# Attention scores from stacked 96-row operands laid out through DRAM, in a one-core transformer block

### What does this kernel compute?

```python
q = (x @ Wq.T + bq).reshape(B, S, N_HEADS, D_K)
k = (x @ Wk.T + bk).reshape(B, S, N_HEADS, D_K)
v = (x @ Wv.T + bv).reshape(B, S, N_HEADS, D_K)
scores = jnp.einsum('bqhd,bkhd->bhqk', q, k) * SCALE
scores = jnp.where(mask, scores, jnp.float32(-10000.0))
attn = jax.nn.softmax(scores, axis=-1) + jnp.float32(1e-09)
ctx = jnp.einsum('bhqk,bkhd->bqhd', attn, v).reshape(B, S, D_MODEL)
return ctx @ Wo.T + bo
```

### What was edited?

K and Q are split side by side in slot 9 and written to DRAM with rows permuted (the weights' columns are permuted on the host), so that heads of a pair stand in 32 rows. Six transfers read K back into `kst` (hi, lo, hi in three blocks of 32 rows, each head of the pair in its own columns, zeros between), three read Q into `qst` (hi, hi, lo). One matmul with 96 rows and 256 columns then gives the scores of two heads with all three passes in it. The small operands of two broadcasts (`rT`, `wT`, `pick_r`, `sel_b`) are padded with zeros to 128 rows; `rT` holds its hi and lo parts in one tile, so that its broadcast takes one matmul for each half in place of two.

```diff
@@ sync: the layout
                     sp.wait_ge(k_ready, at(e, KT, KT))
                     if later(e):
+                        sp.wait_ge(kst_ready, at(e - 1, KST, KST))
                         sp.wait_ge(s_done, at(e - 1, STEPS, STEPS))
-                    for j in range(HT):
-                        sp.dma_start(kbd[DK * j:DK * j + DK, :, :, :, j, :].bitcast(F32).rearrange("p c s t n -> p (c s t) n"),
-                                     kT[DK * j:DK * j + DK].rearrange("p c s t n -> p (c s t) n")).then_inc(kbd_ready, 16)
+                    sp.dma_start(k_rows.rearrange("c t p n -> p (c t) n"), kT.rearrange("p c t n -> p (c t) n")).then_inc(k_rows_in, 16)
+                    sp.wait_ge(q_ready, at(e, KT, KT))
+                    if later(e):
+                        sp.wait_ge(qst_ready, at(e - 1, QST, QST))
+                    sp.dma_start(q_rows.rearrange("c t p n -> p (c t) n"),
+                                 qT_both[:].bitcast(F32).rearrange("p c t n -> p (c t) n")).then_inc(q_rows_in, 16)
+
+                    sp.wait_ge(k_rows_in, at(e, 16, 16))
+                    for o in range(2):
+                        for block, part in ((0, 0), (1, 1), (2, 0)):
+                            row = 2 * DK * block + DK * o
+                            sp.dma_start(kst[row:row + DK, o, :, :].bitcast(F32).rearrange("p (t i) n -> p t (i n)", t=KT),
+                                         k_rows[part].rearrange("t (o d i) n -> o d t (i n)", o=2, d=DK)[o]).then_inc(kst_ready, 16)
+                    sp.wait_ge(q_rows_in, at(e, 16, 16))
+                    for block, part in ((0, 0), (1, 0), (2, 1)):
+                        row = 2 * DK * block
+                        sp.dma_start(qst[row:row + 2 * DK].bitcast(F32).rearrange("p (t i) n -> p t (i n)", t=KT),
+                                     q_rows[part].rearrange("t (r i) n -> r t (i n)", r=2 * DK)).then_inc(qst_ready, 16)
@@ tensor: the scores
                 if q == 0:
-                    pe.wait_ge(q_ready, at(a, KT, KT))
-                    pe.wait_ge(kbd_ready, at(a, KBD, KBD))
+                    pe.wait_ge(qst_ready, at(a, QST, QST))
+                    pe.wait_ge(kst_ready, at(a, KST, KST))
...
                 pe.matmul(b_s[q % 2][:], ident_b[:], mask_b[:].unsqueeze(1).broadcast_to([P, 4, P]), start=True, stop=False)
-                t, heads = c // 2, slice(c % 2 * 4, c % 2 * 4 + 4)
-                m = passes(b_s[q % 2][:], [x[:, t, SEQ * s:SEQ * s + SEQ] for x in qT],
-                           [kbd[:, part, s, t, heads, :].rearrange("p j n -> p (j n)") for part in range(2)], start=False)
+                for k in range(2):
+                    m = pe.matmul(b_s[q % 2][:, GT * k:GT * k + GT], qst[0:STACK, 2 * c + k, SEQ * s:SEQ * s + SEQ],
+                                  kst[0:STACK, :, 2 * c + k, SEQ * s:SEQ * s + SEQ], start=False, stop=(k == 1))
@@ tensor: the broadcast of the softmax's reciprocals
                             for kt in range(KT):
-                                for part in range(2):
-                                    m = pe.matmul(b_m[:, GT * kt:GT * kt + GT], pick_r[:, kt, :], rT[part][:],
-                                                  start=(part == 0), stop=(part == 1))
+                                m = pe.matmul(b_m[:, GT * kt:GT * kt + GT], pick_r[:, kt, :], rT[:],
+                                              start=True, stop=True)
```

More of the change, by code:

```diff
@@ L36 @@
 QUADS = HEADS // 4
+PAIRS = HEADS // 2
+STACK = 3 * 2 * DK
 STEPS = GS * QUADS
@@ L51 @@
 ATTN_EPS = 1e-9
+LO_ROW = 32
 PARTS = 3
@@ L116, in build @@
         mask_b = sb("mask_b", [P, P], BF16)
-        pick_r = sb("pick_r", [HEADS, KT, P], F32R)
-        sel_b = sb("sel_b", [PARTS * E, E, P], BF16)
+        pick_r = sb("pick_r", [P, KT, P], F32R)
+        sel_b = sb("sel_b", [P, E, P], BF16)
         eps_col = sb("eps_col", [P, 1])
@@ L156, in build @@
         rs1, rs2, rs3 = (sb(n, [P, GS]) for n in ("rs1", "rs2", "rs3"))
-        zT, qT = pair("zT", [P, KT, GT]), pair("qT", [P, KT, GT])
-        kT = early_view(2, GS, KT, SEQ)
-        kbd = sb("kbd", [P, 2, GS, KT, HT, SEQ], F32R)
+        zT = pair("zT", [P, KT, GT])
+        qT_both = sb("qT", [P, 2, KT, GT], F32R)
+        qT = [qT_both[:, part] for part in range(2)]
+        k_rows = nc.dram_tensor("k_rows", (2, KT, P, GT), F32, kind="Internal").ap()
+        q_rows = nc.dram_tensor("q_rows", (2, KT, P, GT), F32, kind="Internal").ap()
+        kT = early_view(2, KT, GT)
+        kst = sb("kst", [P, 2, PAIRS, GT], F32R)
+        qst = sb("qst", [P, PAIRS, GT], F32R)
         v_s = late_view(GS, D)
@@ L169, in build @@
         pT = [pT_early[:, 0], pT_early[:, 1], pT_late[:, 0], pT_late[:, 1]]
-        rT = pair("rT", [HEADS, GT])
+        rT = sb("rT", [P, GT], F32R)
+        rT_hi_rows, rT_lo_rows = rT[0:HEADS, :], rT[LO_ROW:LO_ROW + HEADS, :]
         cu = early_view(GS, KT * SEQ)
@@ L176, in build @@
         z2T = pair("z2T", [P, KT, GT])
-        lT_or_pick = sb("lT_or_pick", [HEADS, GT])
+        lT_or_pick = sb("lT_or_pick", [P, GT])
         lT, pick_raw = lT_or_pick[0:E, :], lT_or_pick[:].rearrange("p (t n) -> p t n", t=KT)
@@ L187, in build @@
         wparts = sb("wparts", [P, GS, PARTS, E], BF16)
-        wT = sb("wT", [PARTS * E, GT], BF16)
+        wT = sb("wT", [P, GT], BF16)
         wbc = late_view(E, GT)
@@ L211, in build @@
             "stats2", "mean2", "var2", "rstd2", "z_ready", "hb_ready"))
-        z_posed, zT_hi, zT_ready, k_done, k_hi, k_ready, kbd_ready = (sem(n) for n in (
-            "z_posed", "zT_hi", "zT_ready", "k_done", "k_hi", "k_ready", "kbd_ready"))
-        q_done, q_hi, q_ready = (sem(n) for n in ("q_done", "q_hi", "q_ready"))
+        z_posed, zT_hi, zT_ready, k_done, k_hi, k_ready, kst_ready = (sem(n) for n in (
+            "z_posed", "zT_hi", "zT_ready", "k_done", "k_hi", "k_ready", "kst_ready"))
+        q_done, q_hi, q_ready, qst_ready = (sem(n) for n in ("q_done", "q_hi", "q_ready", "qst_ready"))
+        k_rows_in, q_rows_in = sem("k_rows_in"), sem("q_rows_in")
         v_done, v_ready, vpad_ready, vs_done, vs_ready = (sem(n) for n in (
@@ L231, in build @@
         ROUTE = 12
-        KBD = 16 * HT
+        KST, QST = 16 * 6, 16 * 3
         W_LOADS = 16 * 28
@@ L309, in _ @@
             pool.memset(p10[:, :, E + 1:E + 2], -2.0).then_inc(consts, 1)
-            pool.memset(kbd[:].bitcast(F32), 0.0).then_inc(consts, 1)
+            pool.memset(kst[:].bitcast(F32), 0.0).then_inc(consts, 1)
+            pool.memset(rT[:].bitcast(F32), 0.0).then_inc(consts, 1)
+            pool.memset(wT[:].bitcast(F32), 0.0).then_inc(consts, 1)
             pool.wait_ge(w_load, W_LOADS)
@@ L483, in step @@
                         act.wait_ge(r_posed, at(f, 1, 1))
-                        act.activation(rT[0][:], b_m[0:HEADS, 0:GT], ACT.Copy).then_inc(rT_hi, 1)
+                        act.activation(rT_hi_rows, b_m[0:HEADS, 0:GT], ACT.Copy).then_inc(rT_hi, 1)
                     if f is not None and t == 5:
@@ L506, in step @@
                             if later(e):
-                                act.wait_ge(kbd_ready, at(e - 1, KBD, KBD))
+                                act.wait_ge(kst_ready, at(e - 1, KST, KST))
                             for kt in range(KT):
-                                act.activation(kT[:, 0, :, kt, :].bitcast(F32R),
-                                               b_s[1][:, GT * kt:GT * kt + GT].rearrange("p (s n) -> p s n", s=GS),
+                                act.activation(kT[:, 0, kt, :].bitcast(F32R), b_s[1][:, GT * kt:GT * kt + GT],
                                                ACT.Identity, bias=bk_s[:, kt:kt + 1]).then_inc(k_hi, 1)
@@ L513, in step @@
                         act.wait_ge(w_posed, at(f, 1, 1))
-                        act.activation(wT[:], b_m[0:PARTS * E, 0:GT // 2].bitcast(BF16), ACT.Copy).then_inc(wT_ready, 1)
+                        act.activation(wT[0:PARTS * E, :], b_m[0:PARTS * E, 0:GT // 2].bitcast(BF16), ACT.Copy).then_inc(wT_ready, 1)
+                    if e is not None and t == 9:
+                        act.wait_ge(q_done, at(e, 1, 1))
+                        if later(e):
+                            act.wait_ge(qst_ready, at(e - 1, QST, QST))
+                        for kt in range(KT):
+                            act.activation(qT[0][:, kt, :], b_s[0][:, GT * kt:GT * kt + GT], ACT.Identity,
+                                           bias=bq_s[:, kt:kt + 1]).then_inc(q_hi, 1)
                     if a is not None and t == 10:
@@ L520, in step @@
                         act.activation(cu.rearrange("p s n -> p (s n)"), b_ct[:], ACT.Copy).then_inc(cu_ready, 1)
[L521 to L526, removed]
                     if f is not None and 9 <= t < 9 + E // 2:
@@ L588, in _ @@
             dve.wait_ge(range_step, 8)
-            dve.wait_ge(consts, 7)
+            dve.wait_ge(consts, 9)
             dve.wait_ge(cleared, 1)
@@ L743, in step @@
```

(26 more changed lines are left out.)

### Where does the old version spend its time?

The page is one execution under the profiler, slowest core; times in us unless marked ns, Lnnn a source line. Parts: engine busy times, 40 slices in busy tenths (PEclk is TensorE's granted clock), DMA queues, the critical chain, the costliest instruction groups (busy, mean ns, idle before and its releaser), DMA issues.

```text
span 3354.2 us, 79430 instructions
## 1 busy us (share of the span) xinstructions
PE 3009.9 (90%) x25344; PEld 2635.3 (79%) x25344; DVE 2560.8 (76%) x5948; ACT 1789.1 (53%) x6982; POOL 1443.7 (43%) x1939
## 2 busy tenths in 40 slices
PE   0007999999999999999999999999999999999998
PEld 0005888888888888888888888888888888888887
DVE  8976777777777777777777777777777777777774
ACT  1004655555555555555555555555555555555654
POOL 3002544444444444444444444444444444444433
PEclk9998999999999999999999999999999999999999
DMA  8641111101110111011101110111011101110110
GB/s 297 239 153 22 22 27 23 27 19 26 24 26 21 24 23 27 20 24 24 27 21 24 24 26 21 24 24 27 20 24 25 26 20 24 24 27 21 24 20 10
DMA packets 115652, 130.11 MB, mean 39 GB/s; under 512 B 13404, under 2 KB 103660, under 8 KB 115204
## 3 DMA queue, kind: packets, MB, share of 16 engines
q1 hardware_dynamic: 99488, 101.84, 13.3%
q0 software_dynamic: 6144, 16.79, 1.8%
q10 hardware_dynamic: 9572, 5.91, 0.7%
HBM read 74.15 MB, written 16.78 MB: 27 GB/s over the span
## 4 chain that ended last, share of the span: by engine, by line
PE 86%; DVE 6%; issue 4%; ACT 1%; DMA 1%; POOL 0%; SPq 0%; DVEq 0%; POOLq 0%
PE b_g L850 11%; PE b_g L852 9%; PE b_g L851 9%; PE b_pt L883 6%; PE b_s L851 5%; PE b_s L852 5%; PE b_s L850 5%; PE b_y L850 5%; PE b_y L851 4%; PE b_y L852 4%; PE b_ct L898 4%; PE b_s L869 4%; DVE lows L565 3%; PE b_m L1018 3%; PE b_m L850 2%
## 5 line engine op out<-in xcount | busy, mean ns | idle before, releaser
L453 ACT ACTIVATE early<-b_s,nm 128x128 f32<-128x128 f32 x2048 | 723.9, 365 | 363.4 <-DVE nm L647 355.3
L372 POOL TENSOR_TENSOR hh_lo<-late,hh_hi 128x256 fp32r<-128x256 f32 x640 | 472.4, 738 | 715.5 <-ACT hh_hi L466 709.3
L850 PE MATMUL b_g<-z2T_hi,gu_w_hi 128*128 128x256 f32 x2560 | 772.8, 302 | 0.0
L852 PE MATMUL b_g<-z2T_hi,gu_w_lo 128*128 128x256 f32 x2560 | 717.0, 280 | 0.0
L851 PE MATMUL b_g<-z2T_lo,gu_w_hi 128*128 128x256 f32 x2560 | 715.1, 279 | 0.0
L368 POOL TENSOR_TENSOR late<-late 128x256 f32<-128x256 f32 x512 | 388.3, 758 | 654.3 <-ACT late L533 334.3
L691 DVE SCALAR_TENSOR_TENSOR late<-late,b_g 128x256 f32<-128x256 f32 x640 | 268.4, 419 | 409.9 <-ACT late L541 406.7
L850 PEld LDWEIGHTS b_g<-z2T_hi,gu_w_hi 128*128 128x128 f32 x2560 | 485.1, 189 | 75.5 <-issue 62.4
L851 PEld LDWEIGHTS b_g<-z2T_lo,gu_w_hi 128*128 128x128 f32 x2560 | 485.3, 190 | 0.0
L852 PEld LDWEIGHTS b_g<-z2T_hi,gu_w_lo 128*128 128x128 f32 x2560 | 483.5, 189 | 0.0
L453 ACT ACTIVATION_READ_ACCUMULATOR early<-b_s,nm 128x1 f32 x2048 | 415.1, 203 | 0.0
(11 more groups left out here) (150 smaller groups left out, 7381.8 us busy)
## 6 DMA issues: line engine op xcount, KB each, us to landing
early<-in_table SPq DMA_DIRECT2D x58, 866.5 KB, 4.3
kbd<-early SPq DMA_DIRECT2D x512, 64.0 KB, 2.5
out<-late SPq DMA_DIRECT2D x64, 256.0 KB, 2.1
late<-in_table,gi POOLq DMA_INDIRECT x128, 2.9
late<-in_down ACTq DMA_DIRECT2D x1, 1024.0 KB
late<-in_gate ACTq DMA_DIRECT2D x2, 512.0 KB
late<-in_up ACTq DMA_DIRECT2D x2, 512.0 KB
late<-in_wq ACTq DMA_DIRECT2D x1, 256.0 KB
```

The source lines that it names most:

```text
L372: pool.tensor_tensor(hh[1][:, u % HBUF, :], hw[:, u % 2, :], hh[0][:, u % HBUF, :].bitcast(F32), ALU.subtract).then_inc(h_lo, 1)
L453: act.activation(pr[:, q % PRS, j, :], b_s[q % 2][:, SEQ * j:SEQ * j + SEQ], ACT.Exp, bias=nm[:, q, j:j + 1], accum_out=sm[:, s, hd:hd + 1 ...
L850: pe.matmul(dst, lhs[0], rhs[0], start=start, stop=False, **kw)
L852: return pe.matmul(dst, lhs[1], rhs[0], start=False, stop=stop, **kw)
```

### How long did it take before?

| what | value |
|---|---|
| time, median of 3 runs (range) | 3357.21 us (3355.79 to 3358.82) |
| profiled execution: its own time, its span | 3356.05 us, 3354.2 us |
| TensorE busy (PE), share of the span | 3009.9 us, 90% |
| VectorE (DVE), ScalarE (ACT), GpSimd (POOL) busy | 76%, 53%, 43% |
| share of PE in the chain that ended last | 86% |
| mean granted clock of TensorE | 0.994 |
| transfers into `kbd`: count, size, issue to landing | 512, 64 KB each, 2.5 us |
| output stores: count, size, issue to landing | 64, 256 KB each, 2.1 us |
| PE waiting for `kbd` at the mask matmul of a score step | 9.1 us in all, 2 times |
| PE idle ahead of the mask matmul at 1488.62 us, that matmul, a usual one | 2.30 us, 0.60 us, 0.39 us |

### What was predicted before the run?

The prediction took TensorE to bound the kernel: 3357 us, less 256 saved on TensorE, plus 64 for the layout stall and 40 for waits on VectorE, gives 3205 us, between 3105 and 3315.

### Did it help?

Slower: a run takes 8.1% more time than it did.

The changed kernel took 3630.71 us (median of 4 runs, 3625.29 to 3634.53) against 3358.02 us before: a ratio of 1.0812, 95% interval 1.0793 to 1.0831. The change makes the kernel 273 us slower.

A forecast was written before the change was run, and what follows sets the result against it.

The forecast's parts named there:

- The layout: Head of each group: K's DRAM store, nine reads and last landing stall TensorE 0.5 to 2 us, 64 us in all.
- 256 less 40: TensorE saves 241 us in score steps and 15 us in reciprocal broadcasts; waits for VectorE take back 40 us.
- The matmuls: Score steps on TensorE: two 256-column matmuls replace three 512-column passes, 0.94 to 0.47 us a step, 241 us over 512 steps.
- The gain on TensorE: Score steps and reciprocal broadcast: TensorE bounds the kernel, so its shorter work comes off the end, 256 us together.
- 40 us for VectorE: Slots 4 and 5: VectorE busy 3.88 of 4 us, so TensorE waits for it about 0.6 us a group.
- The path to the other side: Group heads: DRAM round trip 4 us longer, stall 5 us, clock lowered behind it, about 3400 us; slower given 0.11.

The follow-up runs named there:

- run 127: Not a label: "that run" did the DRAM layout for the first group only, against the changed kernel, 3281.1 us; 127 us is TensorE's waits in it.

### Why was the prediction wrong?

The main cause of the loss is the new layout of K and Q through DRAM: it ends after TensorE wants the scores, and TensorE stands idle for 5.2 us at the head of each group, where the kernel before had 0.5 us, none of it for K or Q in the groups measured. With the layout done for the first group alone, and nothing else taken away, the kernel took 3281.1 us in place of 3630.7. The layout therefore costs 350 us, where I had forecast 64, and the rest of the change is worth 75 us, where I had forecast 256 less 40.

**The matmuls, right.** I forecast that a score step falls from 0.94 to 0.47 us on TensorE; the median step shows 0.47 us. TensorE's work did shrink.

**The layout, the mechanism right and the size wrong.** I forecast a stall at the head of each group of 0.5 to 2 us. The sum was 3 us for K's store, 6 us to issue nine reads, and 2.5 us until the last one lands. On the mean over the groups the store took 3.0 us and the last issue began 4.0 us behind the first; but the last read landed 7.9 us after its issue. That landing is the term that was mis-sized. I had also taken it that TensorE needs the scores 11.0 us after K's layout begins, as before; it now ran out of work after 10.3 us. I had counted issues and one landing, not the bytes: the nine reads move 1.57 MB in 11.7 us, 134 GB/s, while the DMA engines are full, where the load of the embedding table, to all 128 rows, ran at 295 GB/s in the first slice of the page. With a third of the reads left out the wait fell to 2.1 us and the time to 3386.5 us. With the same reads written to rows spread over all 128 partitions, not to 16 or 32 neighbours, they landed in 2.6 and 3.3 us (medians for K and Q, 5.0 and 7.3 before that) and the kernel took 3416.3 us. So the rows that a read writes set its rate, unless it is the order of the pieces in DRAM, which that run changed with them. About 2.4 us of wait remain even then, from the chain of store, issues and landing.

The Trainium skill, SBUF — State Buffer, section on the DMA port swizzle, gives 104 GB/s for rows 0 to 15 and 189 GB/s for rows 0 to 31, measured at 1 MiB, since these reach 4 and 8 of 16 ports. By that page 0.79 MB for K and as much for Q, one behind the other, would take 7.6 + 4.2 = 11.7 us, an estimate. In sum the trace agrees, with 11.7 us from the first read's issue to the scores; in its parts it does not, with 8.7 us until K's last read had landed and 2.9 us more for Q's.

**The gain on TensorE, the step that failed beside it.** I took TensorE for the bound of the stretch from a group's first scores to the projection of K (slots 0 to 8) and allowed 40 us for VectorE there. Of the 256 us only 34 came off that stretch, 0.53 us a group, even with the layout gone: 222 us were lost where I had put 40. In that run 127 us of TensorE's waits there are for VectorE, which is busy 93% and 97% in slots 4 and 5. I had read VectorE at 3.88 of 4 us in one stretch before, and still priced it at 0.6 us a group. Two further runs, both with the layout done once, show that TensorE no longer set the pace. Leaving out the mask matmuls too, 85 us of TensorE's busy time, moved the time from 3281.1 to 3286.0 us. Cutting VectorE's maximum of the scores from 684 to 284 ns, TensorE's work untouched, moved it to 3153.0 us. Whether the maximum counts by its time in VectorE's queue or by its place ahead of the exponentials stays open; VectorE is busy only 79% over slots 0 to 8, so its load alone does not explain all of them.

The other 44 us that the kernel with one layout gains were not forecast: the eight matmuls a group that multiply `wT` and `sel_b` were padded from 24 to 128 rows, and a pair of them went from 0.32 to 0.15 us.

**The path to the other side, named but put too far off.** I gave 0.11 to "slower", with a stall that grows to 5 us and lowers the clock behind it, at 3400 us. The stall was 5.2 us, and behind the one shown TensorE ran at 1.2 GHz, the lower level of its clock, for 3.4 us. The 3400 us were too low by my own terms: 5 us x 64 = 320 us in place of 64 give 3461 us. The time came out above that because the gain set against the stall was not there. Behind the stall little was lost to the slow clock: slots 0 to 8 take 32.85 us with the stall and 32.11 us without, 47 us in all.

### What carries over to other kernels?

Price transfers on a path with little slack by all the bytes in the queue and by the rows that they write, not by the landing time of a smaller one: eight transfers of 64 KB to 16 rows each, which landed in 2.5 us, said little of nine that move three times the bytes. When one engine is busy all the time and another over 90% in some of the same slots, do not count on what is taken from the first: slots 4 and 5 here grew from 6.9 to 7.6 us with less work for TensorE. Leaving out a suspected transfer altogether, with the semaphores still met, separates its cost from the gain that it was bought for.

### What did the runs show of the hardware?

The same nine reads, with the same bytes and the same pieces of 4 KB, landed in 5.0 us (K) and 7.3 us (Q, whose reads stand behind K's) when each wrote 16 or 32 neighbouring rows, and in 2.6 and 3.3 us when each wrote 32 rows 4 apart or 64 rows 2 apart, the order of reading in DRAM being changed too. The issue was not free of it: six K reads took 2.69 us to issue to neighbouring rows and 3.65 us to spread ones, in the groups shown.

Two matmuls of 256 columns with 24 rows took 0.32 us until the next matmul began, and 0.15 us when their operands were padded with zeros to 128 rows.
